# Two phases for the first 512 tokens, and the last pass's bias row on VectorE

### What is the reference?

```python
xn = layernorm(x)                                   # per token, no scale or shift
q  = xn @ Wq + bq
k  = xn @ Wk + bk
qw = softmax((q @ Wqa + bqa) / 8, over tokens)       # 16 heads of 64
k  = k * sum_over_tokens(qw * q)
kw = softmax((k @ Wka + bka) / 8, over tokens)
s  = (sum_over_tokens(kw * k) * q) @ Wt + bt + q
h  = square(relu(xn @ W_fc.T))                       # 1024 -> 4096
y  = h @ W_proj.T                                    # 4096 -> 1024
c  = spikes of 5 steps of mem = 0.9 mem + y - reset  # a count of 0 to 5
out = x + s * silu(c / 5)
```

### Which lines change?

The first 512 tokens are taken together. In phase 1, `first_hmm` makes the 32 groups of hidden features for 512 tokens (matmuls of 512 columns) as W_fc arrives, and the squares are kept in HR. In phase 2, `first_ymm` adds them into eight PSUM banks as W_proj arrives. All of W_fc is loaded before W_proj, with staging in AB2 and then in buffers that are free by then. The layer norms of tokens 512 to 1023 are made within phase 1, and ScalarE issues the stores of the first 1024 tokens. Slot 64 is the first of 14 blocks in the old manner, and the work hung on slots starts there. In the last pass the bias row is spread over the partitions once, and VectorE adds it to each half tile.

```diff
-WQ0 = 32
-WQA0 = 72
-QSC0 = 104
-SQ0 = 184
+WQA0 = 80
+WK0 = 86
+QSC0 = 112
+SQ0 = 192
 WKB0 = SQ0 + 61
 KSC0 = SQ0 + 68
 SK0 = KSC0 + 32
 M0 = SK0 + 67
 FB = M0 + 39
...
+WQ_AT = {64: (0, 3), 68: (3, 6), 72: (6, 8)}
+WK_AT = {WK0 + 3 * i: 8 + i for i in range(8)}
+BN1_AT = {2: 4, 4: 5, 12: 6, 14: 7}
+NORM1_AT = {6: 4, 7: 5, 17: 6, 18: 7}
...
+        STG1 = [AB2F[:, 8192 + i * 1024:8192 + (i + 1) * 1024] for i in range(8)]
+        STG2 = [YS[:, 0:1024], YS[:, 1024:2048], CNTF, XS[:], X[:, 0:1024], X[:, 1024:2048], XTF, XNPF]
+        STGQ = [HRF[:, 6144:7168], HRF[:, 7168:8192], XS[:]]
...
-            sp.dma_start(I128[:], I128_d.ap()).then_inc(sem["lc"], 16)
-            load_x(0)
-            load_x(1)
-            sp.dma_start(BCOL, bcol_d.ap()).then_inc(sem["lc"], 16)
-            sp.dma_start(YS[:, 0:256], Wa_d.ap()).then_inc(sem["lc"], 16)
-            sp.dma_start(YS[0:1, 256:288], ba_d.ap()).then_inc(sem["lc"], 16)
-            for i in range(NPIECE):
-                if i >= NSTG:
-                    sp.wait_ge(sem["wcast"], i - NSTG + 1)
-                sp.dma_start(stg(i), piece_src(i)).then_inc(sem[f"w{i % NSTG}"], 16)
-                if i in (20, 24):
-                    load_x(2 + (i - 20) // 4)
-            for g in range(24, NG):
+            for gt in range(4):
+                load_x(gt)
+                if gt == 1:
+                    sp.dma_start(I128[:], I128_d.ap()).then_inc(sem["lc"], 16)
+            for i in range(32):
+                if i >= 8:
+                    sp.wait_ge(sem["wcast"], i - 7)
+                sp.dma_start(STG1[i % 8], Wfc_d[i // 4, i % 4]).then_inc(sem[f"w{i % 8}"], 16)
+                if i == 3:
+                    sp.dma_start(BCOL, bcol_d.ap()).then_inc(sem["lc"], 16)
+                    sp.dma_start(CNTF[:, 0:256], Wa_d.ap()).then_inc(sem["lc"], 16)
+                    sp.dma_start(CNTF[0:1, 256:288], ba_d.ap()).then_inc(sem["lc"], 16)
+                if i in (7, 8, 16, 17):
+                    load_x(i - 3 if i < 9 else i - 10)
+            for i in range(32):
+                sp.wait_ge(sem["wcast"], 32 + i - 7)
+                if i < 2:
+                    sp.wait_ge(sem["norm"], 4)
+                elif i == 2:
+                    sp.wait_ge(sem["bias"], 5)
+                elif i in (4, 5):
+                    sp.wait_ge(sem["norm"], 8)
+                elif i == 6:
+                    sp.wait_ge(sem["tr"], 16)
+                    sp.wait_ge(sem["st_ft"], 16 * 4)
+                elif i == 7:
+                    sp.wait_ge(sem["st_fn"], 16 * 4)
+                sp.dma_start(STG2[i % 8], Wpr_d[i]).then_inc(sem[f"w{i % 8}"], 16)
+                if i in (16, 17):
+                    sp.wait_ge(sem["hmm"], NJ)
+                    sp.dma_start(xnf(i - 14), xn_d[i - 14]).then_inc(sem[f"lf{i % 2}"], 16)
...
-            for i in range(NPIECE):
-                po.wait_ge(sem[f"w{i % NSTG}"], 16 * (i // NSTG + 1))
-                po.tensor_copy(piece_dst(i), stg(i)).then_inc(sem["wcast"], 1)
-                if i == 18:
-                    prep_store(0)
-                if i == 40:
-                    prep_store(1)
-            for g in range(WQ0, NG):
+            for i in range(32):
+                po.wait_ge(sem[f"w{i % 8}"], 16 * (i // 8 + 1))
+                po.tensor_copy(fc_dst(i), STG1[i % 8]).then_inc(sem["wcast"], 1)
+            for i in range(32):
+                po.wait_ge(sem[f"w{i % 8}"], 16 * (4 + i // 8 + 1))
+                po.tensor_copy(pr_dst(i), STG2[i % 8]).then_inc(sem["wcast"], 1)
...
+            def first_hmm(j):
+                pe.wait_ge(sem["wcast"], 4 * (j // 4) + 4)
+                if j == 0:
+                    pe.wait_ge(sem["trev"], 8)
+                if j >= 2:
+                    pe.wait_ge(sem["relu"], j - 1)
+                for c in range(CH):
+                    ins = pe.matmul(PS[4 + j % 2][:], fc_cols(j, c), XNF512[:, c], start=(c == 0), stop=(c == 7))
+                ins.then_inc(sem["hmm"], 1)
+            def first_ymm(j):
+                pe.wait_ge(sem["wcast"], 32 + j + 1)
+                pe.wait_ge(sem["sqr"], j + 1)
+                if j == 0:
+                    pe.wait_ge(sem["relu"], NJ)
+                    pe.wait_ge(sem["trev"], 16)
+                for t in (2, 0, 1, 3):
+                    for nh in range(2):
+                        ins = pe.matmul(PS[2 * t + nh][:], h_slot(j)[:, t * 128:(t + 1) * 128],
+                                        AB2[:, j * 1024 + nh * 512:j * 1024 + (nh + 1) * 512],
+                                        start=(j == 0), stop=(j == NJ - 1))
+                    if j == NJ - 1 and t != 3:
+                        ins.then_inc(sem["y0"], 1)
+                ins.then_inc(sem["ymm"], 1)
...
                 if k < 2:
-                    pe.wait_ge(sem["mev"], 36)
+                    pe.wait_ge(sem["cbev"], 2)
                 elif k < 62:
-                    pe.wait_ge(sem["fmul"], k - 1)
+                    pe.wait_ge(sem["fsum"], k - 1)
                 else:
-                    pe.wait_ge(sem["relu"], NG)
+                    pe.wait_ge(sem["relu"], NC)
                 if k % 4 == 0:
                     pe.wait_ge(sem[f"lx{(k // 4) % 2}"], 16 * (k // 8 + 1))
                 xn = final_xn(t // 2)
                 for c in range(CH):
-                    pe.matmul(bank[:], xn[:, c * 256 + (t % 2) * 128:c * 256 + (t % 2) * 128 + 128],
+                    ins = pe.matmul(bank[:], xn[:, c * 256 + (t % 2) * 128:c * 256 + (t % 2) * 128 + 128],
                               HR[:, 8192 + c * 1024 + nh * 512:8192 + c * 1024 + nh * 512 + 512],
-                              start=(c == 0), stop=False)
-                pe.matmul(bank[:], ONES[0:1, :], CROW[:, nh * 512:(nh + 1) * 512],
-                          start=False, stop=True).then_inc(sem["fmm"], 1)
+                              start=(c == 0), stop=(c == 7))
+                ins.then_inc(sem["fmm"], 1)
+            def bias_row():
+                pe.wait_ge(sem["mev"], 36)
+                for nh in range(2):
+                    pe.matmul(PS[6 + nh][:], ONES[0:1, :], CROW[:, nh * 512:(nh + 1) * 512],
+                              start=True, stop=True).then_inc(sem["cbm"], 1)
             pe.wait_ge(sem["lc"], 64)
             pe.wait_ge(sem["bias"], 5)
-            for cp in range(4):
-                transposes(0, cp)
-            for g in range(NG):
+            for m in range(2):
+                for cp in range(4):
+                    transposes(m, cp)
+            for j in range(NJ):
+                first_hmm(j)
+                if j in TR1_AT:
+                    transposes(*TR1_AT[j])
+            for j in range(NJ):
+                first_ymm(j)
+            for g in range(G0, NG):
...
+            def first_store(m):
+                if m > 0:
+                    ac.wait_ge(sem["st_fn"], 16 * m)
+                    ac.wait_ge(sem["st_ft"], 16 * m)
+                ac.wait_ge(sem["norm"], 2 * m + 2)
+                ac.wait_ge(sem["trev"], 4 * m + 4)
+                ac.dma_start(xtm_d[m], (XNP if m == 1 else XT)[:]).then_inc(sem["st_ft"], 16)
+                ac.dma_start(xn_d[m], xn_out(m)).then_inc(sem["st_fn"], 16)
+            def first_y_evac():
+                for i, t in enumerate((2, 0, 1, 3)):
+                    if t != 3:
+                        ac.wait_ge(sem["y0"], i + 1)
+                    else:
+                        ac.wait_ge(sem["ymm"], NJ)
+                    ac.copy(y_slot(t)[:, 0:512], PS[2 * t][:]).then_inc(sem["yev_a"], 1)
...
+            def bias_row_out():
+                ac.wait_ge(sem["cbm"], 2)
+                for nh in range(2):
+                    ac.copy(CB[:, nh * 512:(nh + 1) * 512], PS[6 + nh][:]).then_inc(sem["cbev"], 1)
...
+            for j in range(NJ):
+                if j >= 2:
+                    ac.wait_ge(sem["sqr"], j - 1)
+                ac.wait_ge(sem["hmm"], j + 1)
+                ac.activation(RBH[:, (j % 2) * 512:(j % 2) * 512 + 512], PS[4 + j % 2][:],
+                              AF.Relu).then_inc(sem["relu"], 1)
+                if j == 2:
+                    first_store(1)
+                if j - 1 in BN1_AT:
+                    rstd(BN1_AT[j - 1])
+                if j in TR1_AT:
+                    tr_evac(*TR1_AT[j])
+                if j in (13, 24):
+                    first_store(2 if j == 13 else 3)
+            first_y_evac()
+            for g in range(G0, NG):
...
+            def first_spike(i):
+                t, k = i // 5, i % 5
+                yt, cs = y_slot(t), cnt_slot(t)
+                if k == 0:
+                    if t == 0:
+                        ve.wait_ge(sem["yev_a"], 4)
+                        ve.wait_ge(sem["yev_d"], 4)
+                    if t >= 2:
+                        ve.wait_ge(sem[f"st_cnt{t % 2}"], 16)
+                    ve.tensor_scalar(cs, yt, TAUS[0], None, ALU.is_gt).then_inc(sem["spk"], 1)
+                else:
```

(191 more changed lines are left out.)

119 lines of the change are left out of this document (71 added, 48 removed).

### What does the profiler show before the change?

The page is one execution under the profiler, slowest core; times in us unless marked ns, Lnnn a source line. Parts: engine busy times, 40 slices in busy tenths (PEclk is TensorE's granted clock), DMA queues, the critical chain, the costliest instruction groups (busy, mean ns, idle before and its releaser), DMA issues.

```text
span 1237.0 us, 24633 instructions; the slowest of 8 cores (1230.4 to 1237.0 us)
## 1 busy us (share of the span) xinstructions
PE 1130.9 (91%) x8480; PEld 734.5 (59%) x8632; DVE 606.7 (49%) x1089; ACT 306.3 (25%) x744; POOL 138.5 (11%) x174
## 2 busy tenths in 40 slices
PE   2375999999999999999999999999999999999991
PEld 1243666666766677667767657776555555556650
DVE  2231576665675534563434373433554553743625
ACT  1021333333333221212121212223222222222210
POOL 4565222211010000000000000000000010000000
PEclk9677999999999999999999999999999999999996
DMA  8999375646453434103434102202454554542010
GB/s 256 329 335 322 115 219 183 209 151 215 159 189 137 138 108 150 53 18 120 154 103 164 60 10 78 79 26 94 161 197 145 187 193 165 179 156 92 2 68 34
DMA packets 55081, 177.97 MB, mean 144 GB/s; under 512 B 6562, under 2 KB 6690, under 8 KB 54450
## 3 DMA queue, kind: packets, MB, share of 16 engines
q1 hardware_dynamic: 43666, 136.02, 34.0%
q0 software_dynamic: 11296, 40.38, 8.2%
HBM read 136.00 MB, written 40.37 MB: 143 GB/s over the span
## 4 chain that ended last, share of the span: by engine, by line
PE 83%; DMA 10%; DVE 2%; issue 2%; POOL 1%; SPq 1%; ACT 0%; DVEq 0%; POOLq 0%; ACTq 0%
PE PS L405 33%; PE PS L391 33%; PE PS L538 9%; DMA HR<-Wfc 4%; DMA HR<-Wproj 4%; PE PS L509 2%; PE PS L541 2%; PE PS L432 1%; PE PS L475 1%; PE PS L375 1%; DVE CNT L718 1%; DMA xtm_scratch<-XT 1%; PE PS L494 1%; DMA XS<-WqkT 1%; POOL AB L342 1%
## 5 line engine op out<-in xcount | busy, mean ns | idle before, releaser
L391 PE MATMUL PS<-XNF,AB 128*128 128x256 bf16 x4096 | 537.9, 275 | 43.2 <-POOL AB L342 41.8
L391 PEld LDWEIGHTS PS<-XNF,AB 128*128 128x128 bf16 x4096 | 403.4, 99 | 201.7 <-issue 47.5
L405 PE MATMUL PS<-AB,H 128*128 128x512 bf16 x1926 | 508.3, 382 | 7.8 <-issue 0.5
L826 DVE TENSOR_TENSOR H<-RB 128x256 bf16<-128x256 f32 x512 | 229.3, 449 | 507.9 <-ACT RB L659 505.3
L659 ACT ACTIVATE RB<-PS 128x256 f32<-128x256 f32 x512 | 196.6, 384 | 794.9 <-PE PS L391 790.5
L405 PEld LDWEIGHTS PS<-AB,H 128*128 128x128 bf16 x2048 | 182.2, 98 | 155.4 <-issue 29.3
L718 DVE SCALAR_TENSOR_TENSOR CNT<-YS,CNT 128x1024 bf16<-128x1024 f32 x128 | 155.9, 1218 | 0.8
L538 PE MATMUL PS<-HR 128*128 128x512 bf16 x482 | 114.6, 379 | 1.6
L538 PEld LDWEIGHTS PS<-HR 128*128 128x128 bf16 x512 | 50.0, 98 | 47.2 <-issue 0.2
L342 POOL CAST AB<-HR 128x1024 bf16<-128x1024 f32 x64 | 68.4, 1071 | 56.4 <-DMA HR<-Wfc 32.2
L334 POOL DMA_DIRECT2D cnt_scratch<-CNT x26 | 14.6, 561 | 421.0 <-DVE CNT L718 421.0
(11 more groups left out here) (89 smaller groups left out, 439.3 us busy)
## 6 DMA issues: line engine op xcount, KB each, us to landing
X<-x SPq DMA_DIRECT2D x64, 512.0 KB, 4.4
HR<-Wfc SPq DMA_DIRECT2D x32, 512.0 KB, 12.7
HR<-Wproj SPq DMA_DIRECT2D x32, 512.0 KB, 11.8
out<-X POOLq DMA_DIRECT2D x32, 512.0 KB, 3.2
XS<-xn_scratch SPq DMA_DIRECT2D x24, 512.0 KB, 3.4
xtm_scratch<-XT POOLq DMA_DIRECT2D x16, 512.0 KB, 3.6
XS<-WqkT SPq DMA_DIRECT2D x16, 512.0 KB, 5.6
HR<-xn_scratch SPq DMA_DIRECT2D x16, 512.0 KB, 4.9
```

What stands on the lines that cost most here:

```text
L391: ins = pe.matmul(PS[4 + j % 2][:, 0:256], AB1[:, w0 + c * 1024:w0 + c * 1024 + 128], xnf(b)[:, c * 256:(c + 1) * 256], start=(c == 0), st ...
L405: ins = pe.matmul(PS[2 * t + nh][:], h2[:, t * 128:(t + 1) * 128], AB2[:, j * 1024 + nh * 512:j * 1024 + (nh + 1) * 512], start=(j == 0), ...
L826: ve.tensor_mul(h2_slot(g), rr, rr).then_inc(sem["sqr"], 1)
```

### How fast was the old version?

| | before |
|---|---|
| median of 3 runs | 1236.37 us (1234.74 to 1256.38) |
| profiled execution, time | 1238.57 us |
| its span on the slowest core | 1237.0 us |
| spans of the 8 cores | 1230.4 to 1237.0 us |
| granted TensorE clock, mean of each core | 0.970 to 0.974 |
| TensorE matmul, busy | 1130.9 us (91%) |
| VectorE, busy | 606.7 us (49%) |
| ScalarE, busy | 306.3 us (25%) |
| GpSimd, busy | 138.5 us (11%) |
| read from memory / written | 136.00 MB / 40.37 MB |

### What happened to the run time?

The edit saved 3.3% of the run time.

| | before | after |
|---|---|---|
| median | 1236.2 us | 1194.62 us (1193.56 to 1196.3, 4 runs) |
| ratio to before, 95% interval | | 0.9669 (0.965 to 0.9688) |
| profiled execution / span of its slowest core | 1238.57 / 1237.0 us | 1196.3 / 1194.7 us |
| spans of the 8 cores | 1230.4 to 1237.0 us | 1186.7 to 1194.7 us |
| TensorE matmul, busy | 1130.9 us | 1104.8 us |

The kernel is 3.3% faster, 41.6 us. The median before is that of four runs, of which one, 1256.38 us, fell in the slower state that some executions show; the ratio leaves it out. In the listing after, `first_hmm` is L464, `first_ymm` L475, `hmm` L491, `ymm` L503, `final` L636, the transposes L449 and the layer norm L860; the threshold passes of the first 512 tokens are L886 and L889.

A forecast was written before the change was run, and what follows sets the result against it. The prediction took the weight stream to bound the start and TensorE to bound nearly all the rest. Its sum was 1236 - 44 (start) - 20 (bias matmul) + 6 (threshold passes and tail) = 1178 us, 8 times in 10 between 1162 and 1198.

The forecast's parts named there:

- The first 512 tokens' product hides under the weight stream: At the start, 111 us of product work overlaps the weight loads, so slot 64 comes at 146 us, 44 less than before.
- the assumed start at 24 us: In phase 1, product work of 111 us begins at about 24 us and could end at 135.
- The bias matmul costs 0.32 us, 20 us for 64: In the last pass, taking 64 bias matmuls of 0.32 us off TensorE saves 20 us.
- The adds on VectorE: In the last pass, 64 adds of about 0.69 us fit VectorE's idle time, except in the tail.
- Twenty threshold passes in one block cost 4 us: Twenty passes of 1.24 us in 20 slots of one block, beside squares and layer norms, overfill VectorE, costing some 4 us.
- The tail costs 2 us: At the kernel's end, VectorE's bias adds find no idle time to hide in and cost about 2 us.
- The way to the slower side: TensorE starved at about half clock: phases take 222 us, slot 64 at 246, kernel about 1278; over 2% slower, chance 0.02.

### Why was the prediction right, and where its sum was off?

The forecast was 1178 us with a range of 1162 to 1198; measured were 1194.62, so direction and range held. The main cause of the 41.6 us is two independent gains, 24.5 from the bias row and 17 from the two phases. With the bias row put back on TensorE the kernel took 1220.42 us against 1237.29 before the change on the same chip, so the two phases alone are worth 17. With the bias row alone moved, in the kernel before, it took 1212.78 against 1237.29, so that part is worth 24.5. The large gain at the start is real, 38.8 us at slot 64, but 18.2 us of it, nearly half, are given back within the next 64 slots. That the range held is in part luck: had the bias row brought only the 20 us that were forecast, the time would have been about 1199.

- *The first 512 tokens' product hides under the weight stream.* Right. TensorE's busy time between 40 and 60 us went from 2.63 to 18.51 us, and slot 64 came at 151.9 us instead of 190.7. The forecast was 146, 44 us gained in place of 38.8. One part of the miss is the assumed start at 24 us: the first product matmul started at 28.31 us, since the transposes ahead of it waited until 22.19 us for small constants whose loads stood behind weight pieces, though the four norms had ended near 18. From there phase 1 took 67 us for about 55 of matmul work. On the slowest core TensorE waited 3.1 us for the relu, 2.34 of them while ScalarE held back its next store until an earlier one had landed, and 1.8 us for weight pieces; the transposes took about 1.8; and the first 27 product matmuls took 8.03 us, 0.30 each, where 0.22 is usual. The weight stream set the end as well: the last W_fc piece was cast at 87.89 us, and the last four groups started at 88.14. What the tokens and stores on that stream cost was not tried. Phase 2 then ran without a gap, at 10.74 us for 49 matmuls.
- *The bias matmul costs 0.32 us, 20 us for 64.* Right in kind, too small. The timeline gives 0.41 us each: the next work follows the first of the eight matmuls after 2.14 us with the ninth and 1.73 without. The chain's 0.32 us is the ninth's share alone; the step up to it also grows. Slots 351 to 480 went from 381.6 to 356.8 us, of which 1.7 are a half tile that falls behind slot 480 in the kernel after; with the bias row alone moved they went to 358.6, 23.0 less for 56 half tiles. The adds on VectorE fit into its idle time as forecast (175.49 us busy of 250 between 850 and 1100 us).
- *Twenty threshold passes in one block cost 4 us.* This is the step that failed, in its size and in what it left out. (Four of the twenty also take 0.69 us and not 1.24.) Slots 64 to 128 took 18.2 us more than before. With 16 of the 20 passes cut to 32 columns they took 7.9 less, so the term it named is twice as large as it said. A term it did not have is as large: the Wk pieces pass one by one through one buffer, eight of them between 207 and 258 us, the last one cast at 257.79 us, and the query scores of slot 112 cannot start before. With 13 of the 16 Wq and Wk pieces not loaded, those slots took 7.3 less; with both taken away, 14.6 less, and 1181.79 us for the kernel. Before the change a piece had four slots and the last one was loaded 12 slots ahead of the first query scores; after it a piece has three slots and the last one is loaded 5 ahead. That stood in the two kernels and was not priced.
- *The tail costs 2 us.* Right in size: from the last matmul's y to the last store the chain runs through two adds of 0.69 us that were not there before, 1.4 us; the last slot to the end took 36.1 us instead of 35.0.
- *The way to the slower side, TensorE held at half clock in both phases.* It did not come: with TensorE busy 15 to 19.9 of every 20 us the granted clock there was 0.91 to 1.00 in the mean of each stretch from 20 to 120 us.

In the order of the sum: forecast 44 + 20 - 4 - 2 = 58 us; measured at the cores' medians, in one execution of each kernel, 38.8 + 24.8 - 18.2 - 2.1 - 0.3 = 43.0, where the medians of the runs differ by 41.6. A second theory fell as well: that most of what is given back comes from the order of GpSimd's and the load queue. With the Wk pieces in up to five buffers the kernel should then have taken 1179 to 1187 us and took 1190.64, because the pieces then stood as a block ahead of the store that the layer norm waits for, as the chain of its slowest core shows. Why 3.6 us remain with both causes taken away, and the 2.1 us after slot 128, stays open; the stretched VectorE operations of the last section may be part of the first.

### What carries over to other kernels?

Work taken off the start does not vanish: what used to be spread over that time is packed into the first stretch behind it, so price that stretch by every engine and every single-buffered load, not TensorE alone. A gain at a stage boundary is best checked by timing the same step in both traces, since a total hides what was won and lost on the way. To price an instruction that is taken out of a full engine, measure from the work before it to the work after it, with and without, rather than by its own row.

### What did the runs show of the hardware?

A matmul of one row by 512 columns took TensorE as long as one of 128 rows, 385 against 379 ns in the rows of the kernel before, and moved the next work back by 0.41 us, about twice the 0.22 us (1.73 / 8) that a full one moves it. Its weight load does not overlap with the matmul before it as the others do. The kernel before, all matmuls of the two lines (shortest, median and longest in ns), then the weight loads around 1001 us:

```profile
L538 PE MATMUL PS<-HR x482: 379/379/389, 857.8 to 1208.9; 128*128 128x512 bf16 x161
L541 PE MATMUL PS<-XS,ONES x64: 384/385/385, 859.6 to 1209.2; 1*128 1x512 bf16 x64
...
1000.90 1.18 PEld L538 LDWEIGHTS PS<-HR 128*128 128x128 bf16 x6
1002.50 0.09 PEld L541 LDWEIGHTS PS<-XS,ONES 1*128 1x128 bf16 x1 [0.42 <-issue]
1002.82 0.55 PEld L405 LDWEIGHTS PS<-AB,H 128*128 128x128 bf16 x4 [0.23 <-issue]
```

The load stands idle for 0.42 us before the one-row weights and for 0.23 us after them; between two of the six full loads of the first row it is 0.12 (1.18 us less six of 0.098, over five gaps). The Trainium skill, "TensorE: Matmul & The Clock Gate", section "Why this matters for your kernels", says that a single matmul of 32 rows takes as long as one of 128; the 385 and 379 ns are in line with it, for one row; the step to the neighbours, 0.41 us, is more than these rows show. The Trainium skill, "TensorEngine Tiling (Array Packing)", section "Key Properties", says that a change of tiling mode drains TensorE; the two idle times could come from that, but no run here shows whether the one-row matmul changes the mode.

A stall also costs clock behind it. In the kernel after, TensorE waited 5.61 us for the query scores' tokens up to 264 us, and the mean granted clock of the stretch, between the levels of 1.2 and 2.4 GHz, fell:

```profile
250.00:270.00 20.00, 14.29 (x105) 9.49 (x106) 7.89 (x17) 4.61 (x13) 4.19 (x5) 0.81 0.47 166
270.00:290.00 20.00, 19.82 (x172) 13.93 (x174) 14.24 (x27) 7.13 (x19) 1.59 (x3) 1.00 0.63 218
```

On this core slots 112 to 116 took 14.7 us, from 258.9 to 273.6, where 7.4 are usual: 7.3 us lost to a wait of 5.61. In finer windows the clock stands at 0.50, the level of 1.2 GHz, from 262 to 268 us, and the first four `ymm` matmuls behind the wait took 1.87 us where four take 1.03.

A VectorE operation that runs beside a cast on GpSimd can take twice as long or more. With most Wq and Wk loads left out and 16 of the threshold passes cut to 32 columns, on the slowest core (L410 is the cast, L1031 the square, L857 the layer norm):

```profile
161.88 1.04 POOL L410 CAST HR<-HR 128x1024 bf16<-128x1024 f32 x1 [0.20 <-DMA HR<-WqkT]
162.02 1.18 DVE L1031 TENSOR_TENSOR RBH<-RBH 128x256 bf16<-128x256 f32 x1
163.14 1.06 POOL L410 CAST HR<-XS 128x1024 bf16<-128x1024 f32 x1 [0.21 <-DMA XS<-WqkT]
163.22 1.52 DVE L857 TENSOR_SCALAR XT<-X,SMF 128x1024 bf16<-128x1024 f32 x1
...
168.27 0.41 DVE L1031 TENSOR_TENSOR RBH<-RBH 128x256 bf16<-128x256 f32 x1
...
184.91 0.81 DVE L857 TENSOR_SCALAR XT<-X,SMF 128x1024 bf16<-128x1024 f32 x1
```

On all eight cores of that run, from 150 to 260 us, none of the 377 squares outside a cast took over 0.43 us, and 56 of the 60 that overlapped one took over 0.55, up to 1.52. The kernel before shows the same, up to 1.52 us, so the change did not bring it; it makes a full VectorE fuller wherever casts fall.
